# Corrections by VectorE, one-pass narrow projections and respread score products in a four-layer kernel

**Trace summary.** How to read it: one execution, slowest core, us unless ns; L and a number is a source line. 1 busy time by engine, 2 the same in 40 slices (tenths; PEclk the granted TensorE clock), 3 DMA queues, 4 the chain that set the end, 5 groups by cost and what they waited for, 6 DMA issues and landing times.

```text
span 3522.5 us, 51833 instructions
## 1 busy us (share of the span) xinstructions
PE 3207.0 (91%) x15110; PEld 1955.9 (56%) x15111; DVE 1807.2 (51%) x4394; ACT 1356.6 (39%) x1937; POOL 379.1 (11%) x413
## 2 busy tenths in 40 slices
PE   6989999999997999999999999998999599999988
PEld 3455455445545555555545455455666367666666
DVE  5454445444444777777745655554222444444442
ACT  1533533434341555555543322322223133333333
POOL 1100100001000000000002111111111311111110
PEclk7899899899887999999999999999999699999999
DMA  7323423432413222222232001001221343333340
GB/s 233 103 85 90 117 80 81 126 97 55 126 41 75 57 58 57 57 57 57 79 129 71 31 30 48 30 33 64 82 85 60 96 89 85 85 85 85 85 85 14
DMA packets 133034, 273.16 MB, mean 78 GB/s; under 512 B 19680, under 2 KB 77472, under 8 KB 120896
## 3 DMA queue, kind: packets, MB, share of 16 engines
q1 hardware_dynamic: 120352, 233.29, 24.0%
q0 software_dynamic: 10464, 28.59, 2.8%
q10 hardware_dynamic: 2128, 10.30, 0.8%
HBM read 172.36 MB, written 104.33 MB: 79 GB/s over the span
## 4 chain that ended last, share of the span: by engine, by line
PE 75%; DVE 10%; issue 5%; ACT 4%; DMA 4%; SPq 1%; DVEq 0%; POOL 0%; ACTq 0%; POOLq 0%
PE bank_u L529 7%; PE pair L513 7%; PE bank L467 6%; PE bank L490 5%; PE pair L569 4%; PE pair L690 3%; PE pair L1886 3%; PE pair L2287 3%; PE pair L2660 3%; PE pair L734 2%; PE bank_m L2624 2%; DVE nmax L853 2%; PE bank L2624 2%; PE pair L478 2%; PE bank_m L490 2%
## 5 line engine op out<-in xcount | busy, mean ns | idle before, releaser
L766 ACT ACTIVATE probs<-pair 128x1024 f32<-128x1024 f32 x512 | 505.4, 1022 | 341.5 <-PE pair L513 338.2
L853 DVE TENSOR_REDUCE nmax<-bank 128x1 f32<-128x512 f32 x679 | 450.2, 685 | 262.0 <-PE bank L490 258.3
L529 PE MATMUL bank_u<-probs,vext 128*32 128x512 f32 x2048 | 288.3, 636 | 0.8 <-ACT probs L766 0.5
L853 DVE TENSOR_REDUCE nmax<-bank_m 128x1 f32<-128x512 f32 x345 | 236.2, 685 | 79.8 <-PE bank_m L490 74.2
L513 PE MATMUL pair<-q_a,k_a 98*128 98x512 f32 x512 | 192.4, 483 | 46.4 <-DVEq L908 23.6
L490 PE MATMUL bank<-k_a,q_a 96*128 96x512 f32 x351 | 185.5, 571 | 9.1 <-DMA k_a<-parts_dram 8.4
L513 PEld LDWEIGHTS pair<-q_a,k_a 98*128 98x128 f32 x512 | 102.6, 223 | 142.3 <-ACT probs L766 63.5
L513 PE MATMUL pair<-q,k 98*128 98x512 f32 x512 | 168.2, 412 | 5.2 <-DVEq L1519 3.3
L490 PE MATMUL bank<-k,q 96*128 96x512 f32 x328 | 151.2, 495 | 16.9 <-DMA k<-parts_dram 10.5
L2001 DVE CUSTOM_DVE_ANT_0 bank<-bank,mask_q 128x256 f32<-128x256 f32 (+1 forms) x318 | 117.6, 422 | 70.6 <-PE bank L1788 53.3
L1911 ACT ACTIVATE probs<-pair 128x896 f32<-128x896 f32 x128 | 115.3, 917 | 87.4 <-PE pair L1806 66.2
(11 more groups left out here) (384 smaller groups left out, 6092.2 us busy)
## 6 DMA issues: line engine op xcount, KB each, us to landing
parts_dram<-parts SPq DMA_DIRECT2D x72, 512.0 KB, 2.8
q_a<-parts_dram SPq DMA_DIRECT2D x32, 512.0 KB, 5.2
k_a<-parts_dram SPq DMA_DIRECT2D x32, 512.0 KB, 7.0
q<-parts_dram SPq DMA_DIRECT2D x64, 256.0 KB, 3.7
xl<-xs SPq DMA_DIRECT2D x31, 512.0 KB
xres<-xs SPq DMA_DIRECT2D x24, 512.0 KB
xs<-xres SPq DMA_DIRECT2D x24, 512.0 KB, 3.0
x_in<-xg SPq DMA_DIRECT2D x74, 128.0 KB, 2.0
```

Of the source, the lines that this page charges most:

```text
L529: ins = nc.tensor.matmul(bank_u[32 * h:32 * h + 32, :], vext[:, kt, kv(g, h), :], probs[:, kt % 2, h * SEQ:(h + 1) * SEQ], start=(kt == 0) ...
L766: nc.scalar.activation(probs[:, kt % 2, hp * 2 * SEQ:hp * 2 * SEQ + n], st.tile(l, name)[:, 0:n], ACT.Exp).then_inc(st.free["act"].sem, 1)
L853: nc.vector.tensor_reduce(nmax[:, g % 2, qt, h:h + 1], sc.tile(l, name)[:], AX, ALU.max, negate=True).then_inc(sc.free["dve"].sem, 1)
```

**Starting point.**

| what | value |
|---|---|
| median of three runs | 3521.26 us (3518.62 to 3525.4) |
| profiled execution | 3524.2 us, its span 3522.5 us |
| TensorE matmul (PE) busy | 3207.0 us, 91% |
| VectorE (DVE) busy | 1807.2 us, 51% |
| ScalarE (ACT) busy | 1356.6 us, 39% |
| GpSimd (POOL) busy | 379.1 us, 11% |
| chain that ended last | PE 75%, DVE 10%, issue 5%, ACT 4%, DMA 4% |

**Computes.**

```python
# layer 0: eight "even" and eight "odd" tokens (1 to 16) make per-sample corrections of both weights
lt = x[:, 1:17, :]; even = lt[:, ::2, :]; odd = lt[:, 1::2, :]
m1 = (even[:, :4, :, None] * odd[:, :4, None, :]).reshape(B, 1024, 256)
m2 = (even[:, 4:, :, None] * odd[:, 4:, None, :]).reshape(B, 256, 1024)
h = gelu(x @ W1.T + scale * einsum('bsd,bhd->bsh', x, m1) + b1)
out = h @ W2.T + scale * einsum('bsh,boh->bso', h, m2) + b2
# layer 2: xp is only 32 wide, so both products behind it contract over 16
xp = u @ W_x
dt_raw, B_raw = split(xp, 2, axis=-1)
dt = clip(softplus(dt_raw @ W_dt + b_dt), 0.0001, 1.0)
ub = u * (B_raw @ W_Bp)              # then h = h * (1 - dt) + ub over the sequence
# layer 3: softmax over a window of 128 keys, 16 heads of 16
p = softmax(where(mask, q @ k.T * scale, -1e30)); o = p @ v
```

**Modification.** Layer 0: the outer products of the corrections leave TensorE and GpSimd. The eight rows are stored to DRAM and loaded back broadcast over all partitions (two transfers of 512 KB a sample), and VectorE multiplies them by one column of the odd tokens for each partition and adds the weights, in eight operations for each weight. TensorE's score products for the maxima of group 3, and the last weighted sums of groups 0 and 1, are put in other places, and the queue of transfers sends the stacks of groups 0 and 1 ahead of the maxima of group 3. Layer 2: the two 16-row products become single f32r passes over 48 rows (high, low and high parts against matching parts of the weights), for which VectorE makes the low parts of `xp` behind ScalarE's copy; the shared expert's output is cut into four pieces put between them, and the order of the last scans changes. Layer 3: the maxima of groups 0 and 1 are spread, group 1's over the output product. The core of the diff; left out are declarations, semaphores, the removed function `correct`, GpSimd's part of it, and ScalarE's order.

```diff
@@ -168,8 +168,7 @@
 def st_plan0(front, back):
     return parts_of(front, back, ("back", [("V", "dve")] + [(("HH", i), "act") for i in range(4)] + e_uses(0)),
                     ("front", [("T", "act"), ("QK0", "dve"), ("QK1", "dve"), ("JJ", "dve")]),
-                    ("back", e_uses(1) + [(("W2", 0), "dve"), (("W2", 1), "dve")] + ([] if front else [("SL", "dve")])),
-                    ("front", [(("W1", 0), "dve"), (("W1", 1), "dve")]),
+                    ("back", e_uses(1) + ([] if front else [("SL", "dve")])),
                     ("back", e_uses(2) + ([] if front else [("GH", "dve")]) + e_uses(3) + [("OT", "act"), ("OUT", "dve")]))
 
 
...
@@ -230,8 +229,8 @@
                      + hs(2) + s3_uses(3)[4:6] + hs(3) + s3_uses(3)[6:]),
                     ("front", [("Q0", "dve"), ("K0", "dve"), ("Q1", "dve"), ("K1", "dve")]),
                     ("back", m_use(3) + hs(4, 5) + turn_uses(0) + hs(6, 7) + turn_uses(1)),
-                    ("front", s3_uses(0) + s3_uses(1)[:4] + m_use(0) + s3_uses(1)[4:]),
-                    ("back", turn_uses(2) + turn_uses(3)))
+                    ("front", s3_uses(0) + s3_uses(1)[:2]), ("back", turn_uses(2)), ("front", m_use(0) + s3_uses(1)[2:4]),
+                    ("back", turn_uses(3)), ("front", s3_uses(1)[4:]))
 
 
 def e3_uses(g, first=0, last=GH):
...
@@ -602,28 +588,28 @@
                         pe_max_rows(pe, l, it, 2)
                     if kt:
                         pe_weigh_values(pe, l, it, 0, kt - 1)
+                    if kt > 1:
+                        maxima(3, 2 * kt - 4, 2 * kt - 2)
             if front:
                 pe_transpose_xn(pe, l, it)
-            if back:
-                pe_weigh_values(pe, l, it, 0, TT - 1)
-            maxima(3, 0, 2)
+            maxima(3, 4, 6)
             if front:
                 pe.wait_ge(*done(st, l, it, "T"))
                 if not back:
-                    pe.wait_ge(dve_setup, 9)
+                    pe.wait_ge(dve_setup, 7)
                 claim("QK0")
                 project("QK0", 0, wq0, 0)
-            maxima(3, 2, 4)
+            maxima(3, 6, 8)
             if front:
                 project("QK0", 1, wk0, 0)
-            maxima(3, 4, 6)
+            maxima(3, 8, 10)
             if front:
                 claim("QK1")
                 project("QK1", 0, wq0, 1)
-            maxima(3, 6, 8)
+            maxima(3, 10, 12)
             if front:
                 project("QK1", 1, wk0, 1)
-            maxima(3, 8, 12)
+            maxima(3, 12, 14)
             if front:
                 claim("JJ")
                 fence(pe)
...
@@ -636,8 +622,10 @@
                                                tq[:, k_, :], start=(k_ == 0), stop=(k_ == KT - 1))
                     if m:
                         ins.then_inc(st.full.sem, 1)
-                maxima(3, 12 + 2 * m, 14 + 2 * m)
-            if back:
+                if m == 0:
+                    maxima(3, 14, 16)
+            if back:
+                pe_weigh_values(pe, l, it, 0, TT - 1)
                 for kt in range(TT):
                     pe_scores_t(pe, l, it, 1, kt, pair, lambda: None)
                     if kt == 1:
...
@@ -646,21 +634,12 @@
                         pe_weigh_values(pe, l, it, 1, kt - 1)
                     if kt == 2:
                         pe_turn_sums(pe, l, it, 0)
-                pe.wait_ge(*ev_ready[1].at(l, it))
-                correct("W2", 0)
-                pe_weigh_values(pe, l, it, 1, TT - 1)
-                correct("W2", 1)
                 if not front:
                     pe_slots(pe, l)
-            if front:
-                pe.wait_ge(*ev_ready[0].at(l, it, 4))
-                for hb in range(2):
-                    correct("W1", hb)
             for kt in range(TT):
                 if back:
                     pe_scores_t(pe, l, it, 2, kt, pair, lambda: maxima(0, 4 * kt, 4 * kt + 2))
-                    if kt:
-                        pe_weigh_values(pe, l, it, 2, kt - 1)
+                    pe_weigh_values(pe, l, it, 2 if kt else 1, (kt - 1) % TT)
                 else:
                     maxima(0, 4 * kt, 4 * kt + 2)
                 maxima(0, 4 * kt + 2, 4 * kt + 4)
...
@@ -911,21 +888,20 @@
                 dve_values(dve, l, it, vbias)
                 maxima(2, 0, 16)
                 ln_stats(dve, l, it, step, 1)
-                for i in range(2):
-                    dve.wait_ge(*rows_loaded[i].at(l, it))
+                maxima(3, 0, 2)
+                dve.wait_ge(*rows_stored.at(l, it))
                 ln_normalise(dve, l, it, 1)
-            maxima(3, 0, 8)
+            maxima(3, 2, 8)
             low(0)
+            maxima(3, 8, 10)
             low(1)
-            maxima(3, 8, 10)
+            maxima(3, 10, 12)
             low(2)
-            maxima(3, 10, 12)
+            maxima(3, 12, 14)
             low(3)
-            maxima(3, 12, 13)
+            maxima(3, 14, 16)
             low(4)
-            maxima(3, 13, 14)
             low(5)
-            maxima(3, 14, 16)
             low(6)
             low(7)
             if back:
...
@@ -934,26 +910,34 @@
                 else:
                     dve_setup1(dve, l)
                 dve_normalise_heads(dve, l, it, step, 0)
-                for i in range(2):
-                    dve.wait_ge(*st.filled(l, it, ("W2", i)))
-                    nc.vector.tensor_tensor(w2e[:, 4 * i:4 * i + 4, :].rearrange("p a n -> p (a n)"), st.tile(l, ("W2", i))[:],
-                                            w2[:, 4 * i:4 * i + 4, :].rearrange("p a n -> p (a n)"),
-                                            ALU.add).then_inc(st.free["dve"].sem, 1)
+                dve.wait_ge(*rows_loaded[1].at(l, it))
+                for half in range(2):
+                    for r in range(4):
+                        at = slice(64 * r, 64 * r + 64)
+                        ins = nc.vector.scalar_tensor_tensor(w2e[:, half:8:2, at], even_rows[:, r, :].rearrange("p (i q) -> p q i", q=4),
+                                                             odd_cols[:, half, 4 + r:5 + r], w2[:, half:8:2, at], ALU.mult, ALU.add)
+                ins.then_inc(w2_ready.sem, 1)
                 if not front:
                     dve_clear_queries(dve, l, 0)
                     dve_slots(dve, l)
-            if front:
-                if not back:
-                    dve.wait_ge(consts_b, N0B)
-                for hb in range(2):
-                    dve.wait_ge(*st.filled(l, it, ("W1", hb)))
-                    nc.vector.tensor_tensor(w1e[:, :, hb * 512:(hb + 1) * 512],
-                                            st.tile(l, ("W1", hb))[:, :].rearrange("p (k n) -> p k n", k=KT),
-                                            w1[:, :, hb * 512:(hb + 1) * 512], ALU.add).then_inc(st.free["dve"].sem, 1)
             maxima(0, 0, 8)
             if back:
                 dve_normalise_heads(dve, l, it, step, 1)
             maxima(0, 8, 16)
+            if front:
+                if back:
+                    dve.wait_ge(*w2_ready.at(l, it, 1))
+                else:
+                    dve.wait_ge(consts_b, N0B)
+                step.mark(nc.vector.tensor_scalar(odd_cols[:], xnT[:, :, 2:17:2], lscale[:, 0:1], None, ALU.mult))
+                step.wait()
+                dve.wait_ge(*rows_loaded[0].at(l, it, 16))
+                for k in range(KT):
+                    for r in range(4):
+                        at = slice(DIM * r, DIM * r + DIM)
+                        ins = nc.vector.scalar_tensor_tensor(w1e[:, k, at], tq[:, :, :].rearrange("p k n -> p (k n)")[:, at],
+                                                             odd_cols[:, k, r:r + 1], w1[:, k, at], ALU.mult, ALU.add)
+                ins.then_inc(w1_ready.sem, 1)
             if back:
                 if not front:
                     dve_clear_queries(dve, l, 1)
...
@@ -1086,10 +1056,9 @@
                 return q_a[96:98, g, :, :]
 
             def load_rows(side):
-
-                for j, first in enumerate((9, 10) if side else (1, 2)):
-                    sp.dma_start(lora[32 * side:32 * side + 4, j, :], xn[first:first + 7:2, 0, 0:DIM])\
-                      .then_inc(rows_loaded[side].sem, 16)
+                tile = (tq[:, :, :], even_rows[:, :, :])[side].rearrange("p a n -> p (a n)")
+                src = rows_dram[4 * side:4 * side + 4, :].rearrange("(o a) n -> o (a n)", o=1)
+                sp.dma_start(tile, src.to_broadcast([P, 4 * DIM])).then_inc(rows_loaded[side].sem, 16)
 
             def stack(g):
                 if back:
...
@@ -1118,16 +1085,20 @@
                     sp.wait_ge(*split.at(l, it, i + 1))
                     dst = parts_dram[side, 0:4 * DIM, :].rearrange("(a f) n -> f a n", a=2)
                     sp.dma_start(dst[at:at + P, :, :], split0(i)).then_inc(parts_stored[SLOT0[i]].sem, 16)
-            if back:
-                sp_max_rows(sp, l, it, 3, q_rows)
             if front:
                 for i in range(4):
```

(148 more changed lines are left out.)

41 lines of the change are left out of this document (23 added, 18 removed).

**Effect.** The edit saved 3.0% of the run time.

| | median us | runs | ratio to before (95% interval) |
|---|---|---|---|
| before | 3519.94 | 3516.95 to 3525.4 | |
| changed | 3414.81 | 3409.08 to 3417.19 | 0.9697 (0.968 to 0.9715) |

The account below looks back on a forecast made before the run. TensorE was taken to bound the kernel wherever the change acts. Gains of 80 us in layer 0, 20 in layer 2 and 5 in layer 3 gave 3521 - 105 = 3416 us, range 3365 to 3465.

Parts of the forecast that it names:

- Removing layer 0's correction products: Layer 0: correction products leave TensorE, saving 12.6 us a batch, plus 2 us a batch for the half-speed work after them.
- The tail of 2 us: Layer 0: the 0.50 clock stays on after the correction products, slowing the work behind them; 2 us a batch added.
- The stacked keys: Layer 0: group 0's scores, now right after group 1, meet stacked rows still in flight; estimated cost 4 us.
- The new places of layer 0's products: Layer 0: a weighted sum and two score products partly fill the wait for VectorE's last low parts; 1.5 us.
- VectorE's share of the corrections: Layer 0: VectorE's burst of eight operations, near 0.42 us each, delays group 1's maxima by some 2 us.
- Layer 2's narrow products: Layer 2: 16-row products fall from 9 to 4 us a batch, less 2.5 us waiting for VectorE; net 2.5 us.
- Layer 3: Layer 3: moving maxima between other products shifts waits rather than removing work; 5 us gained.
- The way to slower: New waits become gaps dropping the clock to 0.50, costing 15 us a batch in layer 0: 3540 us; slower at 0.04.

**Why the total was right, and its parts were not.**

The kernel went from 3519.94 to 3414.81 us, ratio 0.9697 (0.968 to 0.9715); 3416 us was forecast. The main cause is that TensorE lost work and did not wait for something else in its place. In layer 0 (59 us gained) the correction products left TensorE, and the new order of the transfers kept the next products from waiting: the two together were worth 11.6 us a batch. In layer 2 (55 us gained) VectorE's new order of scans shortened a wait of TensorE and the half clock behind it, 5.0 to 6.0 us a batch, and the cheaper narrow products gave 2.7 us a batch. Forecast were 80, 20 and 5 us for layers 0, 2 and 3; the traces show 59, 55 and -5 us. The sum agreed by luck, because the errors cancelled.

1. **Removing layer 0's correction products (forecast: 12.6 us of work a batch and 2 us of half clock).** Too large, 14.6 us against 11.6. With the corrections left out of the kernel before and the new order of transfers a batch took 116.1 us instead of 127.75 us, and the kernel 3434.01 us, ratio 0.9741 (0.9713 to 0.9769). The 12.6 us were durations added up, and these overlap: in one batch the products held TensorE for 10.2 us. Nor did all of them run at half clock: they began at 528.06 us, the window from 525 to 530 us was granted 1.00, the next 0.67 and only the one after 0.50. The tail of 2 us was not tried by itself.

2. **The stacked keys (forecast: a cost of 4 us a batch in the changed kernel).** Here the step failed. The wait is real, but the change itself takes it away, and the prediction did not read the order of the queue as a term. The old order sends group 3's maxima first. These wait for ScalarE and for their own store, so the stacks behind them left 7.2 us after the last store, where they leave after 3.2 us now. With the corrections left out and the old order the kernel took 3482.82 us, ratio 0.9902 (0.9874 to 0.9929), with 3.6 us a batch of this wait; with the changed kernel and only the old order put back, 3455.93 us, ratio 0.9801 (0.977 to 0.9833), with 4.7 us a batch. In the changed kernel it was 0.7 us in six batches. So leaving the corrections out was worth 5.7 us a batch alone and 11.6 us with the new order as well. The new order alone, with the corrections still on TensorE, was not tried; the kernel before had no such wait for it to shorten.

3. **The new places of layer 0's products (forecast: a gain of 1.5 us a batch).** Wrong in sign. The wait they should have filled was 3.4 us and is 3.6 us, and moving the weighted sum away uncovered two waits for ScalarE, 8.7 us in six batches. They do cover 4.3 us in six batches of the wait for the stacked keys, which is less. With the old places (but for group 1's sum) a batch took 117.9 us instead of 119.2 us, and the kernel 3405.29 us, ratio 0.9679 (0.9647 to 0.971), an interval that overlaps the changed kernel's.

4. **VectorE's share of the corrections (forecast: a cost of 2 us a batch, at 0.42 us for an operation).** The size is about right and the duration was not: 0.68 us for the second weight, 0.48 us for the first, since 0.42 us was taken from another kind of operation. The changed kernel's batch is 3.1 us longer than the one without corrections, 1.4 us of which are the new places; 1.7 us are left for VectorE and the broadcasts. Which of the two costs it was not tried.

5. **Layer 2's narrow products (forecast: 9 us a batch to 4, less 2.5 us of new waiting).** The net of 2.5 us came out, by luck: both of its terms were mis-sized. The 9 us were the durations added up, but the two kinds run at the same time (starts 0.01 us apart), and held TensorE for 5.5 us. Put back as two-pass products in the changed kernel they cost 2.7 us a batch: 3441.21 us, ratio 0.979 (0.9762 to 0.9819). The new wait for VectorE was 0.25 us in the whole batches, not 2.5: a quarter of the expert's output covered nearly all of it. The Trainium skill, "TensorE: Matmul & The Clock Gate", Part 3 (The mechanism), says that products which use different row groups of the array can be in flight at once. The trace agrees: the two kinds lie in rows 0 to 15 and 32 to 47.

6. **The scan order of layer 2 (no term in the forecast).** This is the step that was missing, and the largest part of layer 2. It alone, in the kernel before, made a batch 5.0 us shorter and the kernel 3484.11 us, ratio 0.9907 (0.9875 to 0.9939); undone in the changed kernel it cost 6.0 us a batch, 3458.38 us, ratio 0.9826 (0.9791 to 0.986). VectorE had made the expert's third hidden piece behind three scans, now behind two. TensorE stood 4.5 us for it; then the clock was granted at 0.50 and 24 instructions took 8.6 us instead of 5.5 us. The row with this wait (20.3 us in all) stood in front of the prediction, which took it as a sign of danger and did not ask which line of the diff moved it. The Trainium skill, same page, Part 1 (What's actually happening), says that the lower clock is the resting state and that activity lifts it; in layer 2 the trace agrees, as the fall follows the wait.

7. **Layer 3 (forecast: a gain of 5 us).** Wrong in sign, though small. Six batches took 542.8, 539.7, 539.6, 539.8 and 535.7 us in five kernels with the new places, and 534.7, 531.1, 532.9, 535.6 and 533.2 us in five with the old: 6.0 us more in the mean. TensorE's largest wait there in the changed kernel is for the stored maxima, `q` from `m_dram`, 17.5 us in six batches. It is not the cause: the kernel before shows no such row, but the four other kernels with the old places wait 16.8 to 18.4 us for the same. What all five kernels with the new places have more of is waiting for the stacked keys (8.1 to 9.9 us in six batches against 3.8 to 4.7), for ScalarE's `hT` (4.7 us against none) and for VectorE's `oc` (8.6 us against 6.0). All waits listed add up to 50 to 52 us against 36 to 43. This was read from the traces; no run put layer 3's places back, so the cause is not shown.

8. **The way to slower (forecast: new waits, each with a fall of the clock behind it).** It came about once in the changed kernel. In the first round of layer 2 TensorE waited 5.7 us for VectorE's low parts of `xp`, the clock stood at 0.50 from 1800 to 1815 us, and the round took 65.5 us instead of 57.4. The forecast charged this wait with 2.5 us in each of eight batches; it made one round 8.1 us longer and cost next to nothing in the others. The old order of transfers brings such a wait in every batch of layer 0, as in point 2.

**What to carry to other kernels.**

Where TensorE is the bottleneck, ask of every removed product what the next one waits for, and read the order of the transfer queue as part of the change: here the same removal was worth 5.7 or 11.6 us a batch. Price products by the stretch from the first start to the next group's start, not by adding their durations, since small ones may run side by side. A wait of several us on TensorE can cost more than itself: 3.1 us in the products behind a wait of 4.5 us here. So a line that only reorders another engine can be worth more than a cheaper product. Before a new wait is blamed for a loss, look for it in the kernels that did not lose.

**What the runs showed of the hardware.**

- After waits of 4.5 and 5.8 us the following 24 instructions began at a granted clock of 0.50 and took 8.6 and 8.5 us; after waits of 1.0 and 2.4 us they took 5.46 us at 1.00. A wait of 3.6 us in layer 0 was followed by a window at 0.58.
- Two waits of the same size need not cost the same behind them. In the first round of layer 2 a wait of 5.7 us was followed by 0.50 for 15 us in the changed kernel. With only the scan order put back, a wait of 5.5 us at the same place was followed by a window at 0.54 and then one at 1.00, and TensorE was busy 51.0 us in that round instead of 57.2.
- The clock also fell with no wait before it. While TensorE did the four-row correction products of the kernel before, busy without a gap, it went from 1.00 to 0.67, and to 0.50 in the window after these:

```profile
525.00:530.00 5.00, 5.00 (x36) 2.65 (x28) 0.68 (x2) 2.52 (x3) 0.00 (x0) 1.00 0.96 226
530.00:535.00 5.00, 5.00 (x21) 2.72 (x20) 2.08 (x2) 0.60 (x1) 0.00 (x0) 0.67 1.01 264
```

- An instruction of a product of four rows and 8 columns still took 254 to 274 ns on TensorE: cutting 256 and 512 columns to 8 left 3.5 us a batch for 24 instructions.
- VectorE's scalar_tensor_tensor over 256 elements took 683 ns with a source stride of four elements and rows of weights spread over four blocks, and 480 ns with both in order. The two differ in both respects, so the stride alone isn't shown to be the cause.
